# Part of the spread routing weights by DMA in the first mixture, and the maxima of the first attention in one row

## The diff under test

In 28 of the 66 units of the first mixture (pairs with p % 4 of 2 or 3, in the first half of the tokens from pair 8 on) there is no selection product. The routing weights are kept in float32 too, turned to one row per expert by four transposes per half (`turn_rows`), copied out by ScalarE, stored to DRAM by one DMA per half, and read back by two broadcast DMAs for each two units into a ring of four buffers (`wide`). In these units the gated product goes back into its own PSUM bank, and the bank is free only after the hidden product. Buffers are moved to make room: the sums use `attnT` and `xnT`, the high parts of a weight of the second attention lie over weights of the first. In the first attention `q_stack` is laid out by (group, half), all four heads take their maxima from row 24, and one DMA places them instead of four; the order model's transfer time goes from 4.2 to 3.2.

```diff
-            q_stack = lb("q_stack", [P, NG, HG, T], F16)
+            q_stack = lb("q_stack", [P, 2 * NG, HG, BANK], F16)
...
-                    sp.dma_start(q_stack[rows, g, h, :], q_flat[rows, g, :]).then_inc(placed, 16)
+                    sp.dma_start(q_stack[rows, 2 * g:2 * g + 2, h, :], q_flat[rows, g, :]).then_inc(placed, 16)
...
-        return [self.q_stack[PITCH1 * h + ROWS1:PITCH1 * h + ROWS1 + 1, g, h, self.columns(half)] for h in range(HG)]
+        return self.q_stack[ROWS1:ROWS1 + 1, 2 * g + half, :, :].rearrange("p h t -> p (h t)")
...
-    order = mixed_order(todo, timed, S_BANKS, ST_BANKS, PROBS, len(plan.units(0)), 4.2, 0.0, aside_of_tail, NG - 1, 6)
+    order = mixed_order(todo, timed, S_BANKS, ST_BANKS, PROBS, len(plan.units(0)), 3.2, 0.0, aside_of_tail, NG - 1, 6)
...
-                    for h, row in enumerate(plan.max_row(a)):
-                        sp.dma_start(row, max_neg[h * HALF:(h + 1) * HALF, a, :]).then_inc(max_loaded[a], 16)
+                    sp.dma_start(plan.max_row(a), max_neg[:, a, :]).then_inc(max_loaded[a], 16)
...
+        GROUP, GROUPS_AHEAD = 2, 4
+        comb_rows = ph.sb("comb_rows", [E, tokens], F32)
+        wide = ph.sb("wide", [P, GROUPS_AHEAD, GROUP, width], F32)
...
-    picks = [u for u, (p, k) in enumerate(units) if p < PAIRS]
+    by_load = [u for u, (p, k) in enumerate(units) if begun and p < PAIRS and p % 4 >= 2 and (k or p >= 8)]
+    loads_of = [by_load[n:n + 2] for n in range(0, len(by_load), 2)]
+    picks = [u for u, (p, k) in enumerate(units) if p < PAIRS and u not in by_load]
...
+            for n, members in enumerate(loads_of):
+                p, k = units[members[0]]
+                if n == 0 or k != units[loads_of[n - 1][0]][1]:
+
+                    sp.wait_ge(rows_ready, k + 1)
+                    sp.dma_start(spread[:, chunk(k)], comb_rows[:, chunk(k)]).then_inc(rows_stored, 16)
+                    sp.wait_ge(rows_stored, 16 * (k + 1))
+                if n >= GROUPS_AHEAD:
+
+                    sp.wait_ge(hidden_done, loads_of[n - GROUPS_AHEAD][-1] + 1)
+                by_side = spread[2 * p:2 * (p + GROUP), chunk(k)].rearrange("(g e) n -> e g n", e=2)
+                for e in range(2):
+
+                    rows = by_side[e:e + 1].broadcast_to([I, GROUP, width])
+                    sp.dma_start(wide[e * I:(e + 1) * I, n % GROUPS_AHEAD, :, :], rows)\
+                        .then_inc(wide_loaded[n % GROUPS_AHEAD], 16)
...
+            def turn_rows(k):
+
+                bank_free("R", k)
+                for t in range(per):
+                    last = nc.tensor.transpose(turn_bank("R", k)[0:E, t * P:(t + 1) * P], scores[k][:, t, :], ident[:, :])
+                last.then_inc(rows_ps, 1)
...
-                    pe.wait_ge(gated_done, u - 1)
+                    pe.wait_ge(*((hidden_done, u - 1) if u - 2 in by_load else (gated_done, u - 1)))
...
                 if u % UNITS == TURN and k + 1 < chunks:
                     turn_weights(k + 1)
+                    turn_rows(k + 1)
...
+            def copy_rows(k):
+                act.wait_ge(rows_ps, k + 1)
+                nc.scalar.activation(comb_rows[:, chunk(k)], turn_bank("R", k)[0:E, 0:width], ACT.Copy).then_inc(rows_ready, 1)
...
+                if u in by_load:
+
+                    at_ps = bank(UP + u % 2)[:, 0:width]
+                    nc.vector.scalar_tensor_tensor(out=at_ps, in0=at_ps, scalar=1.0 / (XS * WS),
+                                                   in1=act_g[:, u % RING, :], op0=ALU.mult, op1=ALU.mult)\
+                        .then_inc(gated_done, 1)
...
+                    n, at = divmod(by_load.index(u), GROUP)
+                    dve.wait_ge(wide_loaded[n % GROUPS_AHEAD], 2 * 16 * (n // GROUPS_AHEAD + 1))
+                    first, second = bank(UP + u % 2)[:, 0:width], wide[:, n % GROUPS_AHEAD, at, :]
```

More of the change, by code:

```diff
@@ L129, in kernel_program @@
         begun = keep("first_weight_halves", [P, KT // 2, 2, E], F16)
+        begun_score = keep("first_weights", [P, KT // 2, E], F32)
         with ExitStack() as layer:
@@ L148, in kernel_program @@
                 causal_attention(nc, phase("attention1", scope), w, q_stack, k_stack, v_group, attn_first, bank,
-                                 (later_loaded, 16 * len(later)), (ins["experts"], wh, wl, x_tok, xh, xl, begun))
+                                 (later_loaded, 16 * len(later)), (ins["experts"], wh, wl, x_tok, xh, xl, begun, begun_score))
         w |= {key: keep(f"w_{key}", shape, dt) for key, (_, shape, dt) in second.items()}
@@ L156, in kernel_program @@
                       loads=(second_loaded, [(w[k], second[k][0]) for k in second]), made=(wu, latent_w),
-                      over=[phases[n] for n in ("norm1", "project1", "attention1")], begun=(begun, attn_first, x_own))
+                      over=[phases[n] for n in ("norm1", "project1", "attention1")], begun=(begun, begun_score, attn_first, x_own, spread))
         with ExitStack() as layer:
@@ L178, in kernel_program @@
                                   begun[:, :, :, :].rearrange("p t m e -> p (t m e)")
-                                  .rearrange("p (v t) -> p v t", t=OWN * P)))
+                                  .rearrange("p (v t) -> p v t", t=OWN * P),
+                                  begun_score[:, :, :].rearrange("p t e -> p (t e)").bitcast(F16)))
             xh, xl = (lb(s, [P, OWN * P], F16) for s in ("xh2", "xl2"))
@@ L296, in clear_some @@
                 for n in range(n0, n1):
-                    g, h = divmod(2 * n, HG)
-                    clear(nc, q_stack[:, g:g + 1, h:h + 2, :])
+                    clear(nc, q_stack[:, n:n + 1, :, :])
             if start:
@@ L676, in blocks @@
         return [(half, g) for half in range(2) for g in range(NG)]
-    def columns(self, half):
-        return slice(half * BANK, (half + 1) * BANK)
     def max_row(self, b):
         half, g = self.blocks()[b]
-        return [self.q_stack[PITCH1 * h + ROWS1:PITCH1 * h + ROWS1 + 1, g, h, self.columns(half)] for h in range(HG)]
+        return self.q_stack[ROWS1:ROWS1 + 1, 2 * g + half, :, :].rearrange("p h t -> p (h t)")
     def units(self, half):
@@ L735, in causal_attention @@
     junk = ph.sb("junk", [P, JUNK, BANK], BF16)
-    experts, wh, wl, x_tok, xh, xl, weight_halves = aside
+    experts, wh, wl, x_tok, xh, xl, weight_halves, score = aside
     attn = attn_tok
@@ L744, in causal_attention @@
     xnT = ph.sb("xnT", [P, BANK], F32)
-    score = ph.sb("score", [P, HALF, E], F32)
     routing = Routing(nc, ph, w, HALF)
@@ L895, in _ @@
                     for h, i, k0, width, col, _ in plan.units(half)[u]:
-                        t = half * HALF + i
-                        last = nc.tensor.matmul(at[:, col:col + width], q_stack[:, g, h, t * P:(t + 1) * P],
+                        last = nc.tensor.matmul(at[:, col:col + width], q_stack[:, 2 * g + half, h, i * P:(i + 1) * P],
                                                 k_stack[:, g, k0:k0 + width], start=True, stop=True)
@@ L913, in _ @@
                     if s == 0 and u == 0:
-                        pe.wait_ge(max_loaded[b], 16 * HG)
+                        pe.wait_ge(max_loaded[b], 16)
                     t = exps_before[a] + u
@@ L922, in _ @@
                         last = nc.tensor.matmul(dst[:, col:col + q1 - q0], k_stack[:, g, j * P:(j + 1) * P],
-                                                q_stack[:, g, h, half * BANK + q0:half * BANK + q1], start=True, stop=True)
+                                                q_stack[:, 2 * g + half, h, q0:q1], start=True, stop=True)
                     last.then_inc(st_full, 1)
@@ L1153, in second_attention @@
     inverse = ph.sb("inverse", [P, NB, OWN, HG], F32)
-    key_taken = ph.sb("k_high_of_low_rows", [P, keys.TAKEN, BANK], F16)
-    q_flat, value, q_taken = own_rows
+    q_flat, value, q_taken, spare = own_rows
+    key_taken = [w["wq"][:, :, :].rearrange("p g n -> p (g n)").bitcast(F16)[:, n * BANK:(n + 1) * BANK] for n in range(2)]
+    key_taken.append(spare)
     early = prob[0:LROWS, 2:4, :, :].rearrange("p a h n -> p (a h n)")
@@ L1404, in _ @@
                         act.wait_ge(slot_free, number[making[job - keys.TAKEN]] + 1)
-                    keys.take(key_taken[:, job % keys.TAKEN, 0:size], slot_bank(number[item])[:, 0:size])\
+                    keys.take(key_taken[job % keys.TAKEN][:, 0:size], slot_bank(number[item])[:, 0:size])\
                         .then_inc(key_taken_ready, 1)
@@ L1453, in _ @@
                     dve.wait_ge(key_taken_ready, job + 1)
-                    nc.vector.tensor_tensor(k_stack[:, a, piece(u)], at[:, 0:size], key_taken[:, job % keys.TAKEN, 0:size],
+                    nc.vector.tensor_tensor(k_stack[:, a, piece(u)], at[:, 0:size], key_taken[job % keys.TAKEN][:, 0:size],
                                             ALU.subtract).then_inc(slot_free, 1)
@@ L1628, in moe_phase @@
     if begun:
-        begun_halves, attn_tok, x_own = begun
```

(62 more changed lines are left out.)

## What the kernel has to compute

```python
# first attention, for each head (D = 8)
attn = softmax(where(causal, q @ k.T / sqrt(D), -inf))
out = attn @ v
# mixture: 64 experts of width 64, the 6 best of 4 groups per token
scores = sigmoid(x @ gate_w.T) + gate_bias
...
comb = zeros((T, E)).at[arange(T)[:, None], topk_i].add(topk_w)      # routing weight of (token, expert)
h = silu(einsum('th,eih->eti', x, eg_w)) * einsum('th,eih->eti', x, eu_w)
routed = einsum('eti,ehi,te->th', h, ed_w, comb)
shared = silu(x @ sg_w.T) * (x @ su_w.T) @ sd_w.T
```

## Where the time went without the edit

| what | value |
|---|---|
| time, median of 3 runs | 498.19 us (498.17 to 498.93) |
| the profiled execution's own time | 497.98 us |
| its span, slowest core (range of cores) | 496.3 us (493.3 to 496.3) |
| TensorE (PE) busy | 428.9 us, 86% of the span |
| VectorE (DVE) busy | 351.0 us, 71% |
| ScalarE (ACT) busy | 309.1 us, 62% |
| GpSimd (POOL) busy | 193.1 us, 39% |
| DMA | 14.80 MB, mean 30 GB/s |
| mean granted clock of TensorE over the cores | 0.929 to 0.947 of full speed |

### One profiled run, no edit

The page is one execution under the profiler, slowest core; times in us unless marked ns, Lnnn a source line. Parts: engine busy times, 40 slices in busy tenths (PEclk is TensorE's granted clock), DMA queues, the critical chain, the costliest instruction groups (busy, mean ns, idle before and its releaser), DMA issues. The chain is left out here.

```text
span 496.3 us, 8133 instructions; the slowest of 8 cores (493.3 to 496.3 us)
## 1 busy us (share of the span) xinstructions
PE 428.9 (86%) x2623; PEld 205.7 (41%) x2623; DVE 351.0 (71%) x966; ACT 309.1 (62%) x569; POOL 193.1 (39%) x234
## 2 busy tenths in 40 slices
PE   1856999899997889999999999935778999977996
PEld 0312334233343244444444444411343555435884
DVE  5399999998976658698556775655877777316773
ACT  2674897398986755655555665526463678546763
POOL 9005365024613225455554555532220212113874
PEclk9987999899999999999999999976689799995999
DMA  5334421203100062000000000000000000000000
GB/s 139 89 85 97 113 72 44 64 2 95 50 1 0 2 185 76 1 2 0 1 0 3 1 1 0 1 1 0 17 12 1 7 7 7 2 1 1 2 1 13
DMA packets 11754, 14.80 MB, mean 30 GB/s; under 512 B 2592, under 2 KB 10272, under 8 KB 11392
## 3 DMA queue, kind: packets, MB, share of 16 engines
q1 hardware_dynamic: 11712, 14.29, 11.1%
HBM read 12.53 MB, written 0.13 MB: 26 GB/s over the span
## 5 line engine op out<-in xcount | busy, mean ns | idle before, releaser
L2081 POOL TENSOR_TENSOR hl_moe<-hidden_moe,hh_moe 128x512 f16<-128x512 f32 x66 | 76.8, 1164 | 71.3 <-ACT hh_moe L1861 70.3
L974 ACT ACTIVATE prob_attention<-ps 128x512 f32<-128x512 f32 x144 | 74.7, 606 | 22.3 <-PE ps L922 21.9
L1861 ACT ACTIVATE hh_moe<-hidden_moe 128x512 f16<-128x512 f32 x66 | 41.6, 630 | 60.5 <-DVE hidden_moe L2024 59.7
L2024 DVE TENSOR_TENSOR hidden_moe<-ps,gated_moe 128x512 f32<-128x512 f32 x64 | 44.2, 691 | 38.9 <-DVE gated_moe L2016 30.2
L897 PE MATMUL ps<-k_stack,q_stack 128*128 128x512 f16 (+1 forms) x192 | 54.0, 353 | 10.3 <-DVE half_max_attention L1067 5.6
L1067 DVE CUSTOM_DVE_ANT_0 junk_attention<-ps,w_causal 128x512 bf16<-128x512 f32 (+3 forms) x128 | 54.8, 483 | 4.4 <-PE ps L897 4.0
L922 PE MATMUL ps<-q_stack,k_stack 128*128 128x512 f16 (+2 forms) x192 | 49.1, 332 | 1.3 <-ACT prob_attention L974 1.0
L1527 PE MATMUL ps<-x_halves,wh 128*128 128x512 f16 x132 | 50.0, 379 | 0.0
L1528 PE MATMUL ps<-x_halves,wl 128*128 128x512 f16 x132 | 50.0, 379 | 0.0
L1529 PE MATMUL ps<-x_halves,wh 128*128 128x512 f16 x132 | 50.0, 379 | 0.0
L1103 POOL TENSOR_SCALAR_AFFINE_SELECT prob_attention<-prob_attention 128x512 f32<-128x512 f32 x32 | 20.0, 638 | 70.2 <-ACT prob_attention L974 70.2
(11 more groups left out here) (266 smaller groups left out, 813.5 us busy)
## 6 DMA issues: line engine op xcount, KB each, us to landing
raw_weights_attention<-in_experts SPq DMA_DIRECT2D x33, 192.0 KB, 2.7
w_pick<-in_pick SPq DMA_DIRECT2D x1, 1024.0 KB, 12.6
q_stack<-q_flat SPq DMA_DIRECT2D x16, 64.0 KB, 2.0
w_k_decay<-in_k_decay SPq DMA_DIRECT2D x1, 960.0 KB, 10.3
w_b_wu<-in_b_wu SPq DMA_DIRECT2D x1, 864.0 KB, 6.9
q_stack<-max_neg_attention SPq DMA_DIRECT2D x36, 1.0 KB
x_tok<-in_x SPq DMA_DIRECT2D x2, 256.0 KB, 3.0
w_b_wq<-in_b_wq SPq DMA_DIRECT2D x1, 512.0 KB, 3.7
```

Of the source, the lines that this page charges most:

```text
L974: nc.scalar.activation(prob[:, n % PROBS, i, 0:width], bank(S_BANKS + t % ST_BANKS)[:, 0:width], ACT.Exp, scale=scale).then_inc(exp_done, 1)
L1861: nc.scalar.activation(hh[:, u % RING, :], hidden[:, u % RING, :], ACT.Copy).then_inc(high_done, 1)
L2024: nc.vector.tensor_tensor(hidden[:, u % RING, :], turn_bank("P", u)[:, 0:width], gated[:, u % RING, :], ALU.mult)\
L2081: nc.gpsimd.tensor_tensor(hl[:, u % RING, :], hidden[:, u % RING, :], hh[:, u % RING, :], ALU.subtract)\
```

## Forecast, written ahead of the run

The prediction took the first mixture to be bound by TensorE, busy 27.97 of 28.00 us from 212 to 240 us. Its sum was 498.2 - 3.3 (mixture) - 0.5 (attention) = 494.4 us, range 491.8 to 497.6.

## On the chip

Run time went down by 0.8%.

The changed kernel took 494.26 us (median of 5 runs, 493.71 to 494.86) against 498.17 us (5 runs): 3.9 us less, ratio 0.992 with a 95% interval of 0.9905 to 0.9935. The profiled execution took 494.04 us with a span of 492.3 us (cores 488.1 to 492.3).

What follows compares the result with a forecast made beforehand.

Steps and rivals of the forecast that it cites:

- The sum: Whole kernel: 498.2 us less 3.3 us in the first mixture and 0.5 us in the first attention gives 494.4 us.
- 3.3 us net in the mixture: First mixture: 6.0 us of products off, less 1.0 us of transposes, 0.9 us of stall and 0.8 us for VectorE.
- the attention: First attention: one issue lands maxima about 1.5 us sooner, 0.7 us won at its end, perhaps 0.2 us returned.
- the end of the stage: First mixture: all 28 selection products counted at 0.215 us each, 6.0 us off the path, with no separate term for its end.
- the held bank: First mixture: gated product holds its PSUM bank longer, but is through before the product two units later needs it; no cost.
- a full VectorE: First mixture, routing of the second half: VectorE busy 24.18 of 28.00 us, about no slack left, 0.8 us taken back.
- The turn and the transposes: First mixture: float32 transposes cost 1.0 us for both halves; the second set waits for the hidden product, some 0.9 us of stall.
- the underrated loss: First mixture: 1.0 us of transposes, 0.9 us of stall and 0.8 us for VectorE's lack of slack while routing.
- the shorter pieces: First attention: copying queries in pieces half as long may return 0.2 us.
- The strongest way to the other side: Mixture loads: over 8 us each, every group waits; 2 us in each of 14 groups, about 501 us; chance of slower 0.11.
- the tightest: First mixture: of the loads of weights, the first has the least time to spare; no size given.

## Review

### Why the prediction came out right, and where it missed

**Main cause.** TensorE set the time of the first mixture, and the change takes products of 512 columns, 0.2155 us each, out of its stream. It drops 28; 26 of them stand ahead of the last gate or up product and are worth 5.6 us. When all 28 were made again, with everything else kept and their results unread, the stage got 4.2 us longer (5.6 us less 1.4 us of waits that go then) and the one comparable execution took 498.72 us, about as much as the kernel before (498.17 us). So in the stream it is TensorE's own time that is won, and not an earlier start of the hidden product on VectorE.

**The sum held.** It said 494.4 us; measured were 494.26 us. The forecast was 3.3 us net in the mixture and 0.5 us in the attention. Measured on like cores: 5.6 us of products and 0.8 us at the end of the stage, less 0.44 us for the float32 transposes ahead of the first gate product, 1.24 us for those at the turn between the halves with their stall, and 1.38 us of waits in the first half, makes 3.4 us; the attention brings 0.6 us. Together 4.0 us against 3.9 us. Three steps on the way were wrong, and partly offset each other: the held bank, the end of the stage, and the way in which the attention gains.

**The held bank was said not to matter, and it does.** The gated product now stays in its PSUM bank until the hidden product has read it. The prediction said that it "is through before the product two units later needs it", and put 0.8 us down to a full VectorE. TensorE waited three times for just that, 1.38 us in sum, while VectorE was routing the second half (24.35 of 28.00 us busy). With loads in the second half of the tokens alone, where no routing runs, these waits were gone and each unit gave its full 0.2155 us. The remedy that looks obvious, the gated product in SBUF, made the stage 2.3 us longer: with two SBUF operands the hidden product took 858 ns in the median instead of 691 ns, and up to 1539 ns where it started under GpSimd's subtraction. So PSUM was the better place for it, waits included.

**The turn and the transposes were sized about right.** 1.0 us for both sets of float32 transposes and 0.9 us of stall were said; the times that the prediction names for the stall (ready at 238.4, hidden product until 239.15) give 0.75 us. Measured: 0.44 and 0.47 us, and 0.78 us of stall, since the bank of the second set is still read by the hidden product.

**The end of the stage was left out.** The prediction counted all 28 products as TensorE's time, 6.0 us. The last two are not: behind the last gate or up product TensorE waits for the chain over VectorE, ScalarE and GpSimd, and with these two products made again, unread, the stretch to the transposes of the sums stayed at 5.4 us. What shortens it from 6.25 to 5.4 us is that the last hidden products don't wait for a selection product. So the gross gain was 5.6 + 0.8 = 6.4 us instead of 6.0, and that made up for the underrated loss, 3.1 instead of 2.7 us. It was luck that the two misses were of one size.

**The attention: right size, wrong cause.** One issue was to let the maxima land 1.5 us sooner and so bring 0.7 us, less 0.2 for the shorter pieces. The weight load of the first product on them came 2.7 us behind the issue instead of 3.7, 1.0 us sooner. With one transfer but the old order of instructions the attention took 136.7 us as before; with the new order 136.1 us. The program gives TensorE its instructions in a fixed order, so data that land sooner help only if the order asks for them sooner. No cost of the shorter pieces could be told from the scatter of the first 37 us (means of 37.2 before and 36.8 us after).

**The loads.** The strongest way to the other side was that reading few rows 64 times over would be slow. A load of 256 KB landed 6.3 us after its issue in the median and 10.3 at most (core 0), two of them run at once for two units, and no wait of VectorE for a load shows in the trace. Some did take more than the 8 us of four units that the prediction named as the limit, and it did no harm: the ring of four buffers lets a load start long before its turn, and late in each half the weights lay ready some 25 us before their use. The first load was the tightest, as the prediction said: it landed 2.3 us before its use. The 501 us given for this way don't follow from its own figures either: 14 groups at 2 us each are 28 us, which would give about 522 us.

**What stays open.** Cores differ by 3 us behind the mixture (166.7 to 169.8 us before, 166.8 to 169.8 after), though nothing of weight changed there. In the profiled executions 3 of 8 attentions were 1.6 to 1.9 us longer before and 1 of 8 was 2.2 us longer after; the granted clock was lower there (0.93 against 0.95 to 0.96 before, 0.92 against 0.94 to 0.95 after), and why it falls on some cores and not on others is open. The slowest core sets the time, so how exactly 4.0 us on like cores meets 3.9 us in the medians is in part luck.

### What to carry to other kernels

Where one engine's instructions follow one another without a gap, an instruction moved off it is worth its distance to the next in the timeline (0.2155 us), not its shown length (0.38 us), and this in full only while the engines that take over have room; look at the busiest stretch of those for what is lost. Where the engine waits for others, as at the end of the stage, the instruction itself is worth nothing, and only the shorter chain counts. If a buffer is now held until a later step, read the distance to its next writer in the stretch with the least slack, not in the steady one. A faster transfer needs an instruction order that uses it.

### What the runs showed of the hardware

The same VectorE product of 128x512 float32 took 691 ns with one operand in PSUM and 858 ns in the median with both in SBUF. Which instruction starts first decides: started under a GpSimd subtraction that reads SBUF, the product ended 0.55 us behind the subtraction's end (1.34 us in all where 0.80 us of the subtraction were left, 1.54 us where 0.99 us were left); started 0.11 us ahead of it, the product took its 0.69 us and the subtraction 1.60 instead of 1.16 us. A VectorE scale of 128x4 that started just behind a GpSimd subtraction took 1.14 to 1.15 us, in the kernels before and after and with the gated product in SBUF; one of the same shape with no subtraction beside it took 0.17 us. Float32 transposes of 128x64 come every 0.11 us at the full clock (four in 0.44 us), float16 ones of 128x128 every 0.055 us (four in 0.22 us).
